# Small SBUF tiles of two layers placed behind the large ones in a two-block transformer kernel

## The edit

No instruction, wait, transfer or shape changes; only places in SBUF do. In the first attention `oTh` and `oTl` (the split attention output, stationary operand of the output projection) come before `den` and `rd` (64 bytes per partition each) and no longer behind them. In the gated layer `ident` (512 bytes per partition) and `minus_half` (16 bytes) are allocated behind `ul` and no longer between `y` and `xn`, so `xn`, `h32`, `hh`, `hl`, `gate`, `u32`, `uh` and `ul` move down.

```diff
@@ attention_l0
         prob = sb("prob", [P, NP, TB, L])
         pT_base = aligned(nc)
         pT = sb("pT", [P, G, TB, L])
+        oTh = sb("oTh", [P, 2, NG, L], F32R)
+        oTl = sb("oTl", [P, 2, NG, L], F32R)
         den = sb("den", [P, NP, TB])
         rd = sb("rd", [P, NP, TB])
-        oTh = sb("oTh", [P, 2, NG, L], F32R)
-        oTl = sb("oTl", [P, 2, NG, L], F32R)
         mask = sb("mask", [P, TB, L])
@@ mlp_l1
         xres = sb("xres", [P, TT, C])
         y = sb("y", [P, TT, C])
         mod = mods["mod1"][1]
-        ident = sb("ident", [P, P])
-        minus_half = sb("minus_half", [P, TT])
         xn = sb("xn", [P, TT, C])
         h32 = sb("h32", [P, CC, T])
         hh = sb("hh", [P, 2, CC, T], F32R)
         hl = sb("hl", [P, 2, CC, T], F32R)
         gate = sb("gate", [P, 2, T])
         u32 = sb("u32", [P, 2, T])
         uh = sb("uh", [P, 4, T], F32R)
         ul = sb("ul", [P, 4, T], F32R)
+        ident = sb("ident", [P, P])
+        minus_half = sb("minus_half", [P, TT])
         spacer = sb("spacer", [P, 1])
```

## What the kernel has to compute

```python
# block 1
x = x + attn(_ln(x) * (scale1 + 1.0) + shift1) * gamma1     # softmax attention, then o @ Wproj.T + bproj
h = _gelu_tanh((_ln(x) * (scale2 + 1.0) + shift2) @ Wfc1.T + bfc1)
x = x + (h @ Wfc2.T + bfc2) * gamma2
# block 2
x = res + ctx @ Wo.T                                        # rotary attention
h = ada_rms(x, time_emb, ln2_w, ln2_tw)
mlp = jax.nn.silu(h @ Wg.T) * (h @ Wu.T) @ Wd.T
return res + mlp
```

## Baseline

| | before |
|---|---|
| time, median of 3 runs (lowest to highest) | 3074.51 us (3072.7 to 3081.01) |
| time of the profiled execution | 3077.81 us |
| its span | 3075.6 us |
| granted TensorE clock, mean over the span | 0.985 |
| TensorE matmul busy | 2948.8 us (96%), 16020 instructions |
| TensorE weight load busy | 2347.9 us (76%) |
| VectorE busy | 1355.8 us (44%) |
| ScalarE busy | 1311.0 us (43%) |
| GpSimd busy | 883.0 us (29%) |
| DMA | 185.39 MB, 60 GB/s on average |

### Profiler output for the unedited kernel

How to read it: one execution, slowest core, us unless ns; L and a number is a source line. 1 busy time by engine, 2 the same in 40 slices (tenths; PEclk the granted TensorE clock), 3 DMA queues, 4 the chain that set the end, 5 groups by cost and what they waited for, 6 DMA issues and landing times. The chain is left out here.

```text
span 3075.6 us, 45430 instructions
## 1 busy us (share of the span) xinstructions
PE 2948.8 (96%) x16020; PEld 2347.9 (76%) x16020; DVE 1355.8 (44%) x3638; ACT 1311.0 (43%) x3273; POOL 883.0 (29%) x740
## 2 busy tenths in 40 slices
PE   6899999997999999999699999699999999999999
PEld 4677777775888888888577777588878888888887
DVE  5777777774322222222566666442333332222222
ACT  4777778775423333322466666322222231111111
POOL 2788888883011111011455555100000000000000
PEclk9999999998999999999899999899999999999999
DMA  3011111115111110111211111411111231111111
GB/s 141 25 49 49 49 49 49 49 39 187 58 48 48 48 49 17 31 48 38 87 47 62 65 65 50 145 55 55 55 55 55 90 123 61 56 41 42 42 41 41
DMA packets 90848, 185.39 MB, mean 60 GB/s; under 512 B 10305, under 2 KB 12993, under 8 KB 88193
## 3 DMA queue, kind: packets, MB, share of 16 engines
q1 hardware_dynamic: 83712, 169.91, 16.1%
q10 hardware_dynamic: 6912, 12.59, 1.2%
HBM read 131.01 MB, written 51.45 MB: 59 GB/s over the span
## 5 line engine op out<-in xcount | busy, mean ns | idle before, releaser
L97 PE MATMUL m_psU<-m_hh,m_up_high 128*128 128x512 f32 x1024 | 407.2, 398 | 13.3 <-PEq L54 6.8
L99 PE MATMUL m_psU<-m_hh,m_up_low 128*128 128x512 f32 x1024 | 402.9, 393 | 0.0
L98 PE MATMUL m_psU<-m_hl,m_up_high 128*128 128x512 f32 x1024 | 402.8, 393 | 0.0
L99 PE MATMUL m_psD<-m_down_high,m_ul 128*128 128x512 f32 x1024 | 402.0, 393 | 0.0
L97 PE MATMUL m_psD<-m_down_high,m_uh 128*128 128x512 f32 x1024 | 402.0, 393 | 0.0
L98 PE MATMUL m_psD<-m_down_low,m_uh 128*128 128x512 f32 x1024 | 401.7, 392 | 0.0
L2602 DVE TENSOR_TENSOR m_u<-m_psU,m_gate 128x512 f32<-128x512 f32 x128 | 88.8, 694 | 632.9 <-PE m_psU L99 632.8
L1599 ACT ACTIVATE m_act<-m_psU,m_b 128x512 f32<-128x512 f32 x128 | 88.1, 688 | 447.5 <-PE m_psU L99 447.4
L721 ACT ACTIVATE a_prob<-a_prob,a_nmax 128x256 f32<-128x256 f32 x512 | 253.3, 498 | 26.8 <-DVE a_nmax L1224 26.8
L97 PE MATMUL a_psF<-a_qkv_high,a_hh 128*128 128x512 f32 (+1 forms) x640 | 244.4, 382 | 20.7 <-PEq L54 13.5
L616 POOL TENSOR_TENSOR a_prob<-a_prob,a_rd 128x512 f32<-128x512 f32 x208 | 232.6, 1136 | 109.8 <-DVE a_rd L1234 108.8
(11 more groups left out here) (199 smaller groups left out, 5849.7 us busy)
## 6 DMA issues: line engine op xcount, KB each, us to landing
a_xin<-x SPq DMA_DIRECT2D x32, 512.0 KB, 4.8
a_xres<-x SPq DMA_DIRECT2D x64, 256.0 KB, 4.3
x<-a_y SPq DMA_DIRECT2D x64, 256.0 KB, 2.0
m_xin<-x SPq DMA_DIRECT2D x64, 256.0 KB, 5.1
m_xres<-x SPq DMA_DIRECT2D x64, 256.0 KB, 5.3
x<-m_y SPq DMA_DIRECT2D x64, 256.0 KB, 2.0
hidden<-m_h SPq DMA_DIRECT2D x8, 1024.0 KB, 5.0
x3h<-m_y SPq DMA_DIRECT2D x32, 256.0 KB, 2.2
```

The costliest lines, as they stand in the source:

```text
L97: eng.matmul(out, stat[0], mov[0], start=first, stop=False)
L98: eng.matmul(out, stat[0], mov[1], start=False, stop=False)
L99: return eng.matmul(out, stat[1], mov[0], start=False, stop=last)
```

## On the chip

Change in run time: -1.1%.

| | before | after |
|---|---|---|
| time, median (lowest to highest) | 3076.46 us (3072.7 to 3081.01), 4 runs | 3043.41 us (3039.41 to 3047.49), 4 runs |
| ratio | | 0.9893, 95% interval 0.9881 to 0.9906 |
| profiled execution, its span | 3077.81 us, 3075.6 us | 3039.44 us, 3037.2 us |
| TensorE matmul busy | 2948.8 us, 16020 instructions | 2909.4 us, 16020 instructions |
| gated layer, start of the first to start of the last `m_psD<-m_down_high,m_uh` | 1092.1 us | 1062.6 us |

What follows compares the result with a forecast made beforehand. TensorE's matmul pace was taken to bound the gated layer; 30.4 us there plus 0.5 counted of the projection's 1.9 us, together 31 us off 3074.5, gave 3043.5 us, range 3038 to 3056.

Steps and rivals of the forecast that it cites:

- main term: Gated layer: 4608 matmuls of 128x512, each 6.6 ns faster, 30.4 us, all on the path.
- TensorE's pace sets the layer: Gated layer, 2500 to 3000 us: TensorE busy for all 500.00 us at clock 1.00, so only matmul pace can move it.
- The dense layer as the measure of what a mended layer does: After the change the gated layer's operands lie as the dense layer's do: 226.7 ns per issue, where it had 233.3.
- The rival of the prediction: Gated layer's own slow pace (three weight streams or a throttle), not the offset: 3074 us, at worst 3080; within 0.3%: 0.05.
- The sum: Gated layer 30.4 us plus 0.5 counted of the first attention projection's 1.9 us: together 31 us off 3074.5.
- The wait for VectorE in front of the layer's first product: Gated layer's start: its first product waits for VectorE's m_hl, and the change does not touch this.
- The first attention's part: First attention's output projection: 384 matmuls, each 5 ns faster, 1.9 us, of which 0.5 counted because of other waits.
- 512 + 16 bytes as one offset: Gated layer: 512 + 16 bytes of small tiles between weights and hh, hl, uh, ul, taken together as causing the slow pace.

## Looking back

### Why the prediction was right

It said 3043.5 us, in a range of 3038 to 3056, faster with a chance of 0.93. The kernel took 3043.41 us. That the two agree to 0.1 us is luck: the four runs took 3039.4 (twice), 3047.4 and 3047.5 us, and kernels with the gated layer just as fast took 3047 to 3048 us. The saving was 33.1 us where 31 were forecast; the 2 us between them are hidden by the median of the kernel before, which rose from 3074.5 to 3076.5 us with a fourth run. What was right is the mechanism and its main term, 29.5 us in the gated layer.

**Main cause.** A matmul of 128x512 in this kernel starts every 226.7 ns if the distance in SBUF between its moving and its stationary operand is a multiple of 256 bytes, and every 233.3 ns if it is 32 or 64 bytes more than one (the 544 bytes of the kernel before are 512 + 32). In the gated layer 4608 of them run back to back, with only 112 transposes of 128x128 between them, so it ran in 1062.6 us where it had taken 1092.1. With the 16-byte tile (32 in SBUF) alone put back in front of the activations the layer took 1092.3 us and the kernel 3073.5, as before; with the 512-byte tile alone put back, 1061.6 and 3047.5.

**TensorE's pace sets the layer.** This held: busy for 500.00 of 500 us before and after at a granted clock of 1.00, with 2208 recorded matmuls after and 2144 before.

**The dense layer as the measure of what a mended layer does.** The same shape ran at 226.7 ns in the dense layer and at 233.3 ns in the gated one, in one trace. It was an inference that the distance made the difference. Moving all the gated layer's tiles by 544 bytes together put the activations back at their old remainder and left the layer at 1062.6 us, so it is the distance and not the place. The rival of the prediction, a pace that is the gated layer's own, is out as well: its three streams of weights are still there, and the clock took nothing back (1.00 before and after).

**The sum.** 4608 x 6.6 ns = 30.4 us was forecast and 29.5 us measured, 6.4 ns per product. The wait for VectorE in front of the layer's first product was said not to change, and it took 3.05 us before and after.

**The first attention's part was over-sized per product, and rightly counted as little.** 5 ns for each of 384 products was said, 1.9 us, of which 0.5 were counted. Between the two profiled executions the groups of 12 became 24 ns shorter, 2.2 ns for each of the 11 distances and 0.8 us in 32 groups; over all executions with and without this part it is 21 to 35 ns, 0.7 to 1.1 us. The pair of products that the 5 ns came from was compared with the settled pace; but even with good operands this group starts behind shorter products of another shape and runs mostly at 230 to 234 ns for its first issues before it settles at 227. With the gated layer's part alone the kernel took 3047.71 us, which can't be told from the 3046.97 and 3047.5 of two kernels that had both.

**Where the reasoning was too coarse.** The prediction spoke of 512 + 16 bytes as one offset. The 512 were harmless, as the dense layer's own products had shown: its uh and ul lie 512 bytes off the down weights and ran at 226.7 ns. The kernel's own indexing says it too: the stationary blocks of 128 columns lie 512 bytes behind one another, so within any group of 12 the two operands of a product go through 0, 512, 1024 and 1536 bytes off a multiple of 2048, even where the tiles are multiples of 2048 apart. The description of the change, a multiple of 2048 bytes, is eight times stricter than the runs ask for. Products 256 bytes off ran at 226.7 ns too.

**What stays open.** Why 256, and whether and which two reads meet: no run here shows it. The Trainium skill, "SBUF — State Buffer", section "Who interferes with whom", gives TensorE one read port for the moving operand and an independent one for the weight load, and says that PE never waits on anyone. That agrees with a pace that held at 226.7 ns while VectorE, ScalarE and the DMA were at work. It does not fit a pace that turns on how far the two operands lie apart; the measurement decides. No run here parted the stationary operand of the product in the array from the next one that is being loaded. The two kernels that set the distance of gate and up apart from that of down were run once each, and the 128 bytes were seen only in the first attention's short groups.

### What to carry to other kernels

All of this was seen on matmuls of 128x512 with a weight load for each, and whether it holds for other shapes or types was not run. Where TensorE is busy all the time, compare the distance of the starts of the same shape between stages, not the busy share: 2.9% were hidden in a stage that was 100% busy before and after. Put small tiles behind the large ones, or round them up to 256 bytes, so that a product's two operands lie a multiple of 256 bytes apart; it costs nothing but space. A short group behind a group of bad distance, or of another shape, gets only a part of the gain.

### What the runs showed of the hardware

- The pace by distance, modulo 256 bytes: 226.7 ns at 0 (at multiples of 512 bytes and at 256 more than one), 233.3 ns at 32 and at 64. At 128, in the first attention's short groups, the last four distances of a group were at 230 to 232 ns (medians), where they are at 227 with good operands. At the clock's lower level, 1.2 GHz, early in the kernel before, three products of this shape took 1.28 us (28.70 to 29.98 us), 427 ns each, which is one clock period for each of the 512 moving columns. At 2.4 GHz the columns alone would take 213.3 ns, an estimate by that count, so the good pace is 13 ns over it and the bad one 20 ns. The Trainium skill, "TensorE: Matmul & The Clock Gate", section "Back-to-back issue gap", has N / 2.4 + 2.5 ns for a single product, an estimate of 216 ns here, and about 131 ns for a sustained stream at N=512; this float32r stream ran at neither.
- The pace has a memory: behind a group of bad distance, products of good distance ran at 241, 224, 231, 236, 228, 232 and 231 ns (down) or 231, 231, 236, 228, 232 and 231 ns (gate) before they settled at 227.
- 32 bytes off a multiple of 2048 are as bad as 544, and a start at an odd place is harmless in itself: 704 bytes past a multiple of 2048 was as fast as 160 when both operands stood there. The Trainium skill, "SBUF — State Buffer", section "Operand start alignment", asks for a multiple of the element size and calls that legality, not speed; every operand here met it at both paces.
- The moment of the clock's rise early in the kernel moved the first projection: 141.3 to 142.4 us in six profiled executions, with either layout of the first attention, and 137.5 and 137.7 us in two with the new one. That is 4 to 5 us, where runs of one kernel differ by up to 13 us; whether it is what parts the unprofiled runs was not traced.
